# Two mixtures of experts around a decoder layer: the first bias added by VectorE, five weight splits among the blocks, rows scaled by TensorE and ScalarE, routing of units 2 and 3 moved forward

**Profile.** One profiled execution on the slowest core, in us unless ns is written; L12 is line 12 of the kernel. 1 busy time (PEld: TensorE's weight loads), 2 busy tenths in 40 slices (PEclk: granted clock), 3 DMA queues, 4 the chain that ended last, 5 costly groups with the idle time before them and its releaser, 6 DMA issues. The chain is left out here.

```text
span 700.3 us, 14282 instructions
## 1 busy us (share of the span) xinstructions
PE 548.0 (78%) x3845; PEld 436.2 (62%) x3845; DVE 409.3 (58%) x1794; ACT 343.3 (49%) x1146; POOL 363.6 (52%) x598
## 2 busy tenths in 40 slices
PE   2979979798888988976879999466879908684990
PEld 2757767576666767755668788345757706563770
DVE  3566666666575665767656233289987666461333
ACT  2646556565655656555445566244563303352660
POOL 6344347556465664654637644327671371654551
PEclk9999999999999999999999999779999965697996
DMA  8009900193000000000021321330110011122315
GB/s 269 19 3 330 330 25 5 48 382 137 28 12 29 5 28 10 11 20 6 13 58 47 88 69 35 110 96 30 46 31 1 13 49 39 54 62 62 86 34 181
DMA packets 44077, 50.82 MB, mean 73 GB/s; under 512 B 5519, under 2 KB 28338, under 8 KB 44002
## 3 DMA queue, kind: packets, MB, share of 16 engines
q1 hardware_dynamic: 30178, 27.93, 13.4%
q10 hardware_dynamic: 9120, 12.99, 5.2%
q0 software_dynamic: 4704, 9.00, 3.8%
HBM read 22.29 MB, written 28.52 MB: 73 GB/s over the span
## 5 line engine op out<-in xcount | busy, mean ns | idle before, releaser
L671 POOL TENSOR_SCALAR ARENA<-ARENA,RCP 128x128 f32<-128x128 f32 (+1 forms) x256 | 112.5, 455 | 146.5 <-DVE RCP L634 146.5
L523 ACT ACTIVATE ARENA<-ARENA,NEGM 128x128 f32<-128x128 f32 (+1 forms) x256 | 114.1, 447 | 136.6 <-DVE NEGM L612 136.6
L612 DVE CUSTOM_DVE_ANT_0 ARENA<-bank,MB 128x128 f32<-128x128 f32 (+1 forms) x256 | 75.9, 352 | 14.7 <-PE bank L346 13.2
L323 PE MATMUL bank<-SPLITS 128*128 128x256 f32 x384 | 63.9, 303 | 13.4 <-DVE SPLITS L577 12.5
L323 PEld LDWEIGHTS bank<-SPLITS 128*128 128x128 f32 x384 | 50.6, 193 | 34.1 <-issue 18.6
L727 POOL TENSOR_TENSOR RSTD<-MV,HALF 128x4 f32<-128x4 f32 (+1 forms) x32 | 31.3, 979 | 70.1 <-DVE MV L721 70.0
L346 PE MATMUL bank<-ARENA 64*128 64x128 f32 (+1 forms) x512 | 60.0, 353 | 9.8 <-ACT ARENA L474 9.8
L375 PE MATMUL bank<-ARENA 128*64 128x256 f32 (+1 forms) x512 | 55.7, 338 | 12.5 <-DVE ARENA L530 11.7
L530 DVE COPY ARENA<-bank 128x384 f32<-128x384 f32 x128 | 63.6, 538 | 2.6 <-PE bank L356 2.5
L634 DVE RECIPROCAL RCP<-RSUM 128x4 f32<-128x4 f32 x64 | 11.4, 178 | 91.1 <-ACT ARENA L523 90.2
L356 PE MATMUL bank<-ident,ARENA 128*128 128x128 f32 x384 | 56.4, 284 | 3.7 <-POOL ARENA L671 3.6
(11 more groups left out here) (281 smaller groups left out, 1284.7 us busy)
## 6 DMA issues: line engine op xcount, KB each, us to landing
slots<-WT ACTq DMA_DIRECT2D x1, 8840.0 KB, 27.4
slots<-WT SPq DMA_DIRECT2D x1, 8320.0 KB, 29.7
RAW<-slots SPq DMA_DIRECT2D x39, 65.0 KB, 1.8
OWN<-slots SPq DMA_DIRECT2D x39, 65.0 KB, 1.8
W1RAW<-in_L_ffn_W SPq DMA_DIRECT2D x8, 256.0 KB, 2.7
CS<-in_ctx SPq DMA_DIRECT2D x8, 128.0 KB, 2.3
X<-in_x ACTq DMA_DIRECT2D x4, 256.0 KB, 11.2
ARENA<-answers SPq DMA_DIRECT2D x4, 256.0 KB, 5.0
```

The costliest lines, as they stand in the source:

```text
L323: last = pe.matmul(bK[:, side * N:(side + 1) * N], l[:, cols], r[:, tok:tok + N], start=k == 0, stop=k == 2)
L523: act.activation(SP[k][:, c:c + w], SP[k][:, c:c + w], ACT.Exp, bias=NEGM[k][:, i:i + 1], scale=-1.0, accum_out=RSUM[k][:, i:i + 1]).then_ ...
L612: dve.tensor_tensor_reduce(out=SP[k][:, c:c + w], in0=bS[i // 2][:, q * T:q * T + w], in1=m, scale=-DH ** -0.5, scalar=HUGE, op0=ALU.add, ...
L671: last = pool.tensor_scalar(SP[k][:, c:c + w], SP[k][:, c:c + w], RCP[k][:, i:i + 1], 1.0, ALU.mult, ALU.mult)
```

**Old kernel.**

| what | value |
| --- | --- |
| median of 3 runs | 705.11 us (704.11 to 705.77) |
| the profiled execution | 702.04 us, its span 700.3 us |
| PE busy | 548.0 us (78%) |
| DVE busy | 409.3 us (58%) |
| POOL busy | 363.6 us (52%) |
| ACT busy | 343.3 us (49%) |
| DMA | 50.82 MB, mean 73 GB/s |

**Reference program.**

```python
x = x + tanh(g_xattn[0]) * L0_xattn(layernorm(x), ctx)   # 16 heads of 64, causal softmax, q, k and v, output Wo + bo
x = x + tanh(g_ffn[0])   * L0_ffn(layernorm(x))          # mixture: logits = x @ Wr + br, top 2 of 8 experts
                                                         #   a, g = split(x @ W1[e] + b1[e]); y = silu(a) * g @ W2[e] + b2[e]
x = x + tanh(g_xattn[1]) * L1_xattn(layernorm(x), ctx)   # self attention, cross attention, relu layer, three layer norms
                                                         #   with gains g1..g3 and offsets beta1..beta3
x = x + tanh(g_ffn[1])   * L1_ffn(layernorm(x))          # mixture: top 2 of 8, silu(x @ w_gate[e]) * (x @ w_up[e]) @ w_down[e]
```

**Patch.** In the first mixture the bias product of TensorE is gone: VectorE adds BIAS1, broadcast to all partitions by one transfer, to the product and writes the sum to SBUF, from where Silu and the gating read it; the pipeline of blocks is one step deeper. Five of the eight splits of the second mixture's weights run on GpSimd among the first mixture's blocks instead of in the decoder. The scaling by gain and offset of the cross stage's rows, two operations of GpSimd per unit, becomes four transposes of TensorE and two copies of ScalarE. The layer norms, choice, slots and scatters of units 2 and 3 are moved forward in the order of the engines, and YBUF, the number of answer buffers, is 8 instead of 4. Split and choice semaphores are merged; such renaming is left out below.

```diff
-XBUF, YBUF = 15, 4
+XBUF, YBUF = 15, 8
...
-        STG = WT[:, 1544:2184]
-        BHI = WT[:, 0:640].bitcast(f32r)
+        STG = WT[:, 1544:2056]
+        BHI = WT[:, 0:512].bitcast(f32r)
+        UPB = [ARENA[:, 2048:2560], ARENA[:, 1536:2048]]
...
-                if routed and hp == (2 if final else 5):
+                if b in (1, 2) and hp == 5:
                     dve_bias_rows(dve, b - 1)
-                if final and hp == 5:
-                    dve_bias_rows(dve, b)
...
-        def dve_bias_rows(dve, e):
-
-            waits_alone(dve, s("rows_set"), (s("bias_loaded"), 64 * (e + 1)), at=6)
+        def dve_bias_rows(dve, half):
+
+            waits_alone(dve, s("rows_set"), (s("bias_loaded"), 32 * (half + 1)), at=6)
             dve.tensor_copy(BHI, STG).then_inc(s("bias_hi"), 1)
-            waits_alone(dve, s("rows_set"), (s("bias_hi"), e + 1), at=6)
-            for dst, cols in ((BIAS1[:, ds(e * 2 * H, 2 * H)], slice(0, 2 * H)), (BIAS2[:, ds(e * D, D)], slice(2 * H, 640))):
-                i = dve.scalar_tensor_tensor(out=dst, in0=BHI[:, cols].bitcast(f32), scalar=LESS[:, 0:1], in1=STG[:, cols],
-                                             op0=ALU.mult, op1=ALU.add)
-            i.then_inc(s("bias_lo"), 1)
-
-        def bias_load(sp, e):
-            at_least(sp, s("bias_lo"), e)
+            waits_alone(dve, s("rows_set"), (s("bias_hi"), half + 1), at=6)
+            dve.scalar_tensor_tensor(out=BIAS2[:, half * 512:half * 512 + 512], in0=BHI.bitcast(f32), scalar=LESS[:, 0:1], in1=STG,
+                                     op0=ALU.mult, op1=ALU.add).then_inc(s("bias_lo"), 1)
+
+        def bias_load(sp, half):
+            at_least(sp, s("bias_lo"), half)
             for part in (0, 32):
-                sp.dma_start(STG[part:part + 1, 0:2 * H], m0_b1[ds(e, 1), :]).then_inc(s("bias_loaded"), 16)
-                sp.dma_start(STG[part:part + 1, 2 * H:640], m0_b2[ds(e, 1), :]).then_inc(s("bias_loaded"), 16)
+                sp.dma_start(STG[part:part + 1, :], m0_b2[half * 4:half * 4 + 4, :].rearrange("(a e) d -> a (e d)", a=1)
+                             ).then_inc(s("bias_loaded"), 16)
...
+                if m == 0 and i >= XBUF + 1 and (i - XBUF - 1) % 5 == 0:
+                    split1_load(sp, (i - XBUF - 1) // 5)
...
-            at_least(pe, s("act_done"), g - 1)
+            at_least(pe, s("act_done" if m else "add_done"), g - 1)
             w = ds(e * 2 * H, 2 * H)
             for k, (l_, r_) in enumerate(((XH, W1HI), (XL, W1HI), (XH, W1LO))):
-                l = pe.matmul(bU[g % 2][:, :], l_[m][g % 2], r_[m][:, w], start=k == 0, stop=m == 1 and k == 2)
-            if m == 0:
-                l = pe.matmul(bU[g % 2][:, :], SEL, BIAS1[:, ds(e * 2 * H, 2 * H)], start=False, stop=True)
+                l = pe.matmul(bU[g % 2][:, :], l_[m][g % 2], r_[m][:, w], start=k == 0, stop=k == 2)
             l.then_inc(s("up_ready"), 1)
...
-            act.wait_ge(s("up_ready"), g + 1)
+            act.wait_ge(s("up_ready" if g >= NB else "add_done"), g + 1)
             at_least(act, s("act_done"), g - 1)
-            act.activation(SILU[g // NB][g % 2], bU[g % 2][:, 0:H], ACT.Silu).then_inc(s("sil_done"), 1)
+            act.activation(SILU[g // NB][g % 2], (bU if g >= NB else UPB)[g % 2][:, 0:H], ACT.Silu).then_inc(s("sil_done"), 1)
...
-            dve.tensor_tensor(ACTB[g // NB][g % 2], bU[g % 2][:, H:2 * H], SILU[g // NB][g % 2], ALU.mult
+            dve.tensor_tensor(ACTB[g // NB][g % 2], (bU if g >= NB else UPB)[g % 2][:, H:2 * H], SILU[g // NB][g % 2], ALU.mult
                               ).then_inc(s("act_done"), 1)
+
+        def dve_block_biased(dve, g, e):
+            dve.wait_ge(s("up_ready"), g + 1)
+            at_least(dve, s("act_done"), g - 1)
+            dve.tensor_tensor(UPB[g % 2], bU[g % 2][:, :], BIAS1[:, ds(e * 2 * H, 2 * H)], ALU.add).then_inc(s("add_done"), 1)
...
-            for i in range(NB + 2):
+            for i in range(NB + 3):
                 if 0 < i < NB:
                     load(i + 1)
                     pe_block_up(pe, i, expert[i])
                 if i + 2 < NB:
                     pe_block_x(pe, i + 2)
-                if 1 <= i <= NB:
-                    pe_block_turn(pe, i - 1)
+                if 2 <= i <= NB + 1:
+                    pe_block_turn(pe, i - 2)
...
-                if i >= 2:
+                if i >= 3:
-                    pe_block_down(pe, i - 2, expert[i - 2])
+                    pe_block_down(pe, i - 3, expert[i - 3])
...
+                if i + 2 < NB:
+                    act_block_hi(act, i + 2)
                 if 0 < i < NB:
                     act_block_silu(act, i)
-                if i + 2 < NB:
-                    act_block_hi(act, i + 2)
-                if 1 <= i <= NB:
-                    act_block_turned(act, i - 1)
-                if i >= 2:
-                    act_block_answer(act, i - 2)
+                if 2 <= i <= NB + 1:
+                    act_block_turned(act, i - 2)
+                if i >= 3:
+                    act_block_answer(act, i - 3)
...
-                dve_block_gated(dve, i)
+            expert = []
+            dve.wait_ge(s("b1_loaded"), 16)
+            for i in range(NB + 1):
+                if i < NB:
+                    if i in (0, NB1):
+                        table_done(dve, 0, i)
+                    expert.append(dve.value_load(TE[0][0:1, i:i + 1], min_val=0, max_val=E - 1))
+                if i >= 1:
+                    dve_block_gated(dve, i - 1)
+                if i < NB:
+                    dve_block_biased(dve, i, expert[i])
                 if i + 2 < NB:
                     dve_block_lo(dve, i + 2)
...
+                if i >= 8 and (i - 8) % 5 == 0 and (i - 8) // 5 < len(EARLY):
+                    pool_split1(pool, (i - 8) // 5)
...
-        def pool_unit_affine(pool, n):
-
-            stage = n // UNITS
-            done = 2 * (n - UNITS)
-            y = rows_of(n).rearrange("p (t d) -> p t d", d=D)
-            full = [128, U * QB, D]
-            pool.wait_ge(s("dyt_ready"), U * (n + 1))
-            pool.tensor_tensor(y, y, BC[:, 2 * stage - 1, :].unsqueeze(1).to_broadcast(full), ALU.mult
-                              ).then_inc(s("dgb_done"), 1)
-            pool.wait_ge(s("dgb_done"), done + 1)
-            pool.tensor_tensor(y, y, BC[:, 2 * stage, :].unsqueeze(1).to_broadcast(full), ALU.add
...
             dve_unit_choice(dve, 0)
+            dve_unit_carry(dve, 0)
             dve_final(dve, 1)
-            dve_unit_carry(dve, 0)
             dve_final_stats(dve, 1)
             dve_unit_slots(dve, 0)
             dve_unit_fed(dve, first + 2)
...
             dve_unit_choice(dve, 1)
             dve_unit_carry(dve, 1)
             dve_unit_slots(dve, 1)
+            dve_unit_stats(dve, first + 3)
             dve_final(dve, 2)
+            dve_final_stats(dve, 2)
             dve_table_counts(dve, 2, bW[1], 64)
             for part in range(3):
                 dve_table(dve, 2, part)
-            dve_final_stats(dve, 2)
-            dve_unit_stats(dve, first + 3)
             dve_unit_rows(dve, 2)
+            dve_final(dve, 3)
+            dve_final_stats(dve, 3)
 
         def dve_blocks1(dve):
             dve_block_lo(dve, NB)
...
                 if i + 2 < NB:
                     dve_block_lo(dve, NB + i + 2)
                 if i == 0:
-                    dve_final(dve, 3)
-                if i == 1:
                     dve_unit_slots(dve, 2)
                     dve_table_counts(dve, 3, bW[2], 64)
-                if i == 2:
-                    dve_final_stats(dve, 3)
-                if i in (3, 5, 6):
-                    dve_table(dve, 3, (3, 5, 6).index(i))
+                if i == 1:
+                    dve_unit_rows(dve, 3)
+                if i in (2, 3, 5):
+                    dve_table(dve, 3, (2, 3, 5).index(i))
                 if i == 4:
-                    dve_unit_rows(dve, 3)
-                if i == 7:
                     dve_unit_choice(dve, 3)
-                if i == 8:
+                if i == 5:
                     dve_unit_carry(dve, 3)
-                if i == 10:
+                if i == 6:
                     dve_unit_slots(dve, 3)
                     dve_table_counts(dve, 4, bW[3], 64)
-                if 10 <= i < 13:
-                    dve_table(dve, 4, i - 10)
+                if 7 <= i < 10:
+                    dve_table(dve, 4, i - 7)
...
-                if i == 1:
+                if i == 0:
                     pe_unit_ranks(pe, 2)
                     pe_unit_counts(pe, 2)
-                if i == 5:
+                if i == 2:
                     pe_unit_route_transposed(pe, 3)
+                if i == 3:
+                    pe_unit_route_logits(pe, 3)
                 if i == 6:
-                    pe_unit_route_logits(pe, 3)
-                if i == 9:
                     pe_unit_ranks(pe, 3)
...
         def pool_blocks1(pool):
             for i in range(NB):
```

(127 more changed lines are left out.)

11 lines of the change are left out of this document (5 added, 6 removed).

**Predicted.** The prediction saw TensorE limiting the first mixture, unit 3's scatters holding the second from block 17, and VectorE busy in the decoder. It summed 7 + 14 + 5 - 1 = 25 us to forecast 680 us, range 667 to 693 us.

**Outcome.** New time over old: 0.9741, so faster.

The changed kernel takes 686.81 us (median of 4 runs, 684.97 to 690.0) against 705.44 us before (median of 4 runs): a ratio of 0.9741, with an interval of 0.9708 to 0.9775. The profiled execution took 690.0 us, 3.2 us over its median, and that of before 702.04 us, 3.4 us under its own, so the two traces differ by 12.0 us where the medians differ by 18.6.

The account below looks back on a forecast made before the run.

Parts of the forecast that it names:

- The wait for unit 3's scatters: Second mixture: blocks from 17 on wait for these scatters; moved forward, GpSimd finishes some 20 us earlier, gaining 14 us.
- the blocks ahead of 17: Second mixture: the clock, granted at 0.66 from 600 to 620 us, leaves these blocks hardly faster.
- Eight answer buffers: Second mixture: they take up GpSimd's backlog of block scatters, as part of the 14 us taken there.
- The bias product: First mixture: removing it frees TensorE of 0.24 us a block, 9.4 us over 39 blocks; 7 us taken as gain.
- The first twelve blocks: First mixture: last batch's routing shares VectorE with the first ten blocks, pipeline drains later; 7 us taken instead of 9.4.
- The way to a slower kernel: First mixture at 2.43 us a block, 16 us lost, and unit 3's scatters still behind: about 716 us; slower, chance 0.03.
- The attention: Attention: the 2 MB broadcast behind the first fill may hold back a context load, costing 1 us.
- The decoder: Decoder: splits and scaling leave GpSimd, VectorE may run freer, first scatters start a little earlier; 5 us gained.

**Why the prediction was right in its time and wrong in its parts.**

The main cause of the gain is the earlier routing of units 2 and 3: put back in its old order alone, with all else changed, the kernel took 700.8 us instead of 686.8, of 705.4 before. So 14.0 of the 18.6 us hang on that order.

- **The wait for unit 3's scatters: right, but not the whole of it.** The prediction read that from block 17 on the second mixture's blocks wait for these scatters (TensorE busy for 8.06 of 20 us) and took 14 us for it. The 39 blocks are 15.7 us shorter in the traces. Its "some 20 us earlier" for the scatters was too much: counted from the mixture's first up product the last one comes 15.7 us earlier. That the blocks ahead of 17 would hardly become faster, because of the clock, was wrong: up to up product 15 the mixture gained 6.8 us, at a granted clock of 0.78 instead of 0.71 over its first 17 blocks, and the step with the wait gained 8.7 us. A wait of 4.5 us for unit 3's rows, which stood among those earlier blocks in TensorE's order, is gone too.
- **Eight answer buffers: a wait removed, no time gained.** They were to take up GpSimd's backlog of scatters. The backlog is there: with four buffers and all else changed TensorE waits 3.8 us for answer copies in the second mixture, with eight for none. But it then waits 0.7 us for loads instead of 3.1, and the kernel takes 687.6 us, the same.
- **The bias product, taken as 7 us gained: wrong, this is the step that failed.** The product's 0.24 us a block did leave TensorE. But the stage lost 10.1 us and 3.3 us more on its way into the decoder. The prediction asked whether the loop of add, Silu and gating, some 1.7 us by its estimate, fits into what TensorE is left with. The loop came out as estimated, at 1.6 us from the add's start to the gating's end. The room was smaller than read: the prediction took 2.03 us a block from one pair of rows and had 1.79 us left, where the later blocks took 1.96 us on average. What it left out is what else stands in ScalarE's order behind that Silu. The answer copy does, and one PSUM bank ties the next down product to that copy. This makes a cycle of 4.2 us for two blocks, 2.10 us a block instead of 1.96. With a second answer bank from block 9 on the later blocks fell to 1.92 us and the kernel to 680.2 us. "Perfetto Trace Analysis" of the Trainium skill, section Matmuls, says to let independent products take turns over PSUM banks, so that copying one out overlaps the next; the measured 2.10 against 1.92 us agrees.
- **The first twelve blocks: seen, but far undersized.** The prediction took 2.4 us off the 9.4 for shared work of VectorE and a later drain. They went from 29.1 to 37.4 us. The last batch's routing stands in VectorE's order between one add and the next gating, and the block's expert is read there in some 0.75 us. Without that reading they took 34.9 us. What the rest comes from stays open; that the routing work delays the add is argued from the order and was not isolated. The clock is no cause of it where it could be told apart: blocks 8 to 12 took 12.2 us at a granted clock of 0.86 in one execution and 12.3 us at 1.00 in another with the same code there, and 8.2 us before. In the first eight blocks, 25.2 us against 20.9, the clock was lower too (0.86 against 0.98), and no run tells the two apart.
- **The way to a slower kernel, at 2.43 us a block: half of it came.** The prediction feared 2.43 us a block on the path through VectorE, with 16 us lost. The stage's mean is 2.43 us now and was 2.16 before, so the loss is 10.1 us. GpSimd's splits, one of its two reasons, are none: with them out of the stage the later blocks kept 2.10 us. Its other half, scatters of unit 3 that stay behind, did not come, and so the kernel is faster. The 716 us that it gave for this case are 705 plus 16 only if the decoder's 5 us are taken off.
- **The attention: the wrong sign.** The prediction had only a cost of 1 us, for the broadcast of the bias. It missed that building one bias row for TensorE's product took VectorE 1.85 us in each batch, while GpSimd, ScalarE and TensorE wait on VectorE. From the operands of the third batch to those of the eighth it took 208.6 us before, 202.6 after and 208.7 with the product put back, 1.2 us a batch, and the first up product came 7.0 us earlier. The changed kernel's trace was a slow one there: in the six traces with this attention the first up product starts between 348.1 and 351.7 us, in the two with the bias rows of before at 358.7 and 359.3 us, so that the gain is 7 to 11 us. The broadcast itself may cost 1 to 3 us: the third batch's context was transposed at 94.6 to 96.0 us with it and at 92.6 and 93.3 us in the two traces without it.
- **The decoder: the size nearly right, the way open, and a cost left out.** 5 us were taken, the stage is 2.7 us shorter. With the routing of units 2 and 3 alone put back it took 120.8 us, 4.8 us under the kernel before; the changed order puts 2.1 us of work into this stage, which the prediction put at nothing. Where the 4.8 us come from was not isolated. The amount of split work in the stage has no part in it: with all eight splits moved back into the decoder, behind the reciprocal roots, it took 122.6 us and the kernel 687.3 us. VectorE's normalising, 777 ns an operation before and 342 in the changed kernel, took 341 ns there too, so that the number of splits beside it does not set its speed. What is left as a cause is the place of splits and shifts in GpSimd's order, and the scaling that went from GpSimd to TensorE and ScalarE.

So it was in part luck that the sum of 25 us came near the 18.6 us. On the add 7 us were expected and 13.4 lost, in the attention 1 us was to be lost and 7 to 11 were won; these two errors of opposite sign met. With the bias added by TensorE's product again and all else changed the kernel takes 683.6 us, with an interval that overlaps the changed kernel's: adding on VectorE gained nothing.

**What to carry to other kernels.**

Taking 0.24 us from the busiest engine gains nothing if the new step lies on a longer cycle: follow one block's result through every engine's written order, and through each bank that has one copy, before counting the loop. When work is prepared for an engine in an earlier stage, the price of that preparation is read in that stage. Where loads wait for scatters that stand in line on one engine, have the scatters' inputs ready sooner; more answer buffers behind them removed a wait here and left the time as it was. Work that is moved forward is paid for in the stage that it moves into: 2.1 us of decoder for 16.3 us of mixture.

**What the runs showed of the hardware.**

VectorE's TENSOR_SCALAR over 128x128 f32 in SBUF took 0.34 us alone. In the kernel before, three in a row took 1.23, 0.63 and 1.45 us, each beside one elementwise operation of GpSimd over 128x512 of 1.27, 0.61 and 1.30 us, and ended with it; the mean was 777 ns. With the same splits placed behind the reciprocal roots, where most end before VectorE begins, it was 341 ns. In the first mixture a gating of 0.43 us, with both inputs in SBUF, took 0.77 us beside GpSimd's cast. "SBUF — State Buffer" of the Trainium skill, section Who interferes with whom, says that VectorE and GpSimd lock a shared pair of ports for a whole instruction, which tensor_scalar can take and a tensor_tensor with two SBUF inputs contends for; these numbers agree. The decoder became only 2.7 us shorter, though these operations took 12.9 us less (9.3 instead of 22.2 us): VectorE's wait for TensorE's products grew from 2.1 to 6.6 us there.

Reading an expert number from SBUF into a register left VectorE idle for 0.74 to 0.81 us in the four blocks of the first mixture in which it stood behind routing work. In the blocks behind them the idle time ahead of the gating was the same 0.29 us with the reading and without it.

The clock differed between executions of the same code: over the first eight blocks it was granted at 0.67 in one trace with 27.8 us, and at 0.86 in another with 25.2 us.
